# An attention and expert layer on one core: finish moved behind the gating product, other PSUM banks, more row and y places

### What is the reference?

```python
xn = layernorm(x)
# attention branch, 16 heads of 16
q = elu(heads(xn @ Wqk + bqk)); kh = q
vh = heads(silu(xn @ Wv + bv)); u = silu(xn @ Wu + bu)
kv = einsum('bhnd,bhne->bhde', kh, vh)          # one 16x16 block per head, summed over a batch's tokens
o = layernorm(einsum('bhnd,bhde->bhne', q, kv), ln_g, ln_b)
attn = (u * o) @ Wo + bo
# expert branch, 8 experts of 512, each token goes to two
w, idx = top_k(softmax(xn @ gate_w.T), 2); w = w / w.sum()
y_e = (silu(xn @ w1_e.T) * (xn @ w3_e.T)) @ w2_e.T
out = x + attn + sum over the two experts of w * y_e
```

### What was edited?

`finish` of a pair stands directly behind `h_mul` in VectorE's queue, ahead of `h_lo`. The second batch's k and v products go to banks 0 and 1, the first batch's stay in 4 and 5; the gate products take 4 and 5, and y takes 0 and 1, so the waits at the start of the second batch, of `hidden` and of the first `down` change. The places for gathered rows go from 8 to 13, those for y from 8 to 16, in other memory. The first drain and the second stay where they were.

```diff
-RING = 8
+EARLY_Y = 5
+RING = 16
-GX = 8
+GX = 13
...
-        ysb = [view(xrow_words, 256 * r, [D]) for r in range(RING)]
-        grow = [xrow_words[:, 256 * RING + 264 * r:256 * RING + 264 * r + D + 2] for r in range(GX)]
+        ysb = [view(area, at, [D]) for at in (0, 256, 3616)] + [view(xrow_words, 256 * r, [D]) for r in range(2)]
+        ysb = ysb + [view(regions, E * WCOLS + 256 * r, [D]) for r in range(RING - EARLY_Y)]
+        grow = [xrow_words[:, 512 + 264 * r:512 + 264 * r + D + 2] for r in range(GX)]
...
-        ps_qv, ps_kv = bank[2:4] + bank[6:8], bank[4:6]
+        ps_qv, ps_kv = bank[2:4] + bank[6:8], (bank[4:6], bank[0:2])
         ps_x, ps_u = ps_qv, bank[0:2]
-        ps_a, ps_b = bank[0:2], bank[2:4]
-        ps_y = bank[4:6]
+        ps_a, ps_b = bank[4:6], bank[2:4]
+        ps_y = bank[0:2]
...
             def y_out(t):
                 act.wait_ge(y_done, t + 1)
                 act.wait_ge(gate_set, t + 1)
+                if t == 2:
+                    for turned in kT_done:
+                        act.wait_ge(turned, 8 * (TT // CH))
+                if t == EARLY_Y:
+                    act.wait_ge(w_lo, 2 * E)
...
                 h_mul(t)
+                if phase(t, 3) is not None:
+                    finish(phase(t, 3))
                 if phase(t, 0) is not None:
                     n_rows(phase(t, 0))
                 h_lo(t)
...
                 if phase(t, 2) is not None:
                     z_lo(phase(t, 2))
-                if phase(t, 3) is not None:
-                    finish(phase(t, 3))
...
                 if t == TB:
-                    pe.wait_ge(kvm_ready, KD)
+                    pe.wait_ge(uT_ready, 2 * NP)
...
                 pe.wait_ge(hl_ready, t + 1)
+                if t == 0:
+                    pe.wait_ge(kvm_ready, KD * BATCHES)
                 wait(pe, y_ready, t - 1)
...
             pe.wait_ge(slot_ready, 4)
-            pe.wait_ge(uT_ready, 2 * NP)
+            pe.wait_ge(kvm_ready, KD)
```

More of the change, by code:

```diff
@@ L878, in kv_blocks @@
                 for c in range(KD):
-                    v.tensor_tensor(kvm[:, c, :], ps_kv[c][:, 0:P], kv_mask[:], ALU.mult
+                    v.tensor_tensor(kvm[:, c, :], ps_kv[b][c][:, 0:P], kv_mask[:], ALU.mult
                                     ).then_inc(kvm_ready, 1)
@@ L1065, in kv @@
                 if t == TB:
-                    pe.wait_ge(kvm_ready, KD)
+                    pe.wait_ge(uT_ready, 2 * NP)
                 for c in range(KD):
-                    last = mm(ps_kv[c][:, 0:P], kv32[r][:, c * P:(c + 1) * P],
+                    last = mm(ps_kv[t // TB][c][:, 0:P], kv32[r][:, c * P:(c + 1) * P],
                               kv32[r][:, D + c * P:D + (c + 1) * P], start=start, stop=stop,
```

### What did one profiled run look like?

How to read it: one execution, slowest core, us unless ns; L and a number is a source line. 1 busy time by engine, 2 the same in 40 slices (tenths; PEclk the granted TensorE clock), 3 DMA queues, 4 the chain that set the end, 5 groups by cost and what they waited for, 6 DMA issues and landing times.

```text
span 319.6 us, 8358 instructions
## 1 busy us (share of the span) xinstructions
PE 254.5 (80%) x3092; PEld 217.9 (68%) x3092; DVE 193.9 (61%) x482; ACT 152.3 (48%) x287; POOL 137.7 (43%) x130
## 2 busy tenths in 40 slices
PE   0329989993958999877979789797789999969940
PEld 0117476642558988775968778696689999969930
DVE  4997899597755678894755758556524333124310
ACT  2967357886656563542435245343432333233320
POOL 5383307600000275454163333562743672668471
PEclk9999899997879999997899799997979999979995
DMA  6999696873832166462334333394652568277442
GB/s 204 419 424 423 223 301 201 186 204 138 261 67 51 36 92 101 61 101 33 52 58 72 58 61 57 52 131 70 95 89 52 85 106 128 38 100 115 60 59 33
DMA packets 43659, 40.72 MB, mean 127 GB/s; under 512 B 31330, under 2 KB 40546, under 8 KB 42436
## 3 DMA queue, kind: packets, MB, share of 16 engines
q0 software_dynamic: 10400, 17.10, 31.7%
q1 hardware_dynamic: 33220, 23.09, 24.8%
HBM read 23.12 MB, written 11.94 MB: 110 GB/s over the span
## 4 chain that ended last, share of the span: by engine, by line
PE 34%; DVE 24%; DMA 15%; issue 11%; ACT 9%; POOLq 3%; POOL 1%; SPq 0%; ACTq 0%; DVEq 0%
PE bank L1146 15%; DMA out<-xrow,to_row 10%; PE bank L1161 7%; PE bank L1200 4%; PE bank L1036 3%; DVE regions L708 3%; ACT regions L503 3%; DMA out<-un 3%; DMA area<-x 3%; ACT regions L577 2%; DVE un L672 2%; DVE regions L917 2%; DVE regions L912 2%; POOLq L433 2%; PE bank L1189 1%
## 5 line engine op out<-in xcount | busy, mean ns | idle before, releaser
L1146 PE MATMUL bank<-regions 128*128 128x128 f16 x1872 | 119.9, 228 | 10.1 <-issue 6.2
L1146 PEld LDWEIGHTS bank<-regions 128*128 x1872 | 115.5, 103 | 14.1 <-issue 13.7
L442 POOL DMA_INDIRECT out<-xrow,to_row x39 | 63.8, 1636 | 98.4 <-DVE gates L906 57.8
L421 POOL DMA_INDIRECT xrow<-halves,from_row x39 | 43.5, 1116 | 55.1 <-DVE gates L906 33.7
L577 ACT ACTIVATE regions<-regions 128x512 f16<-128x512 f32 x39 | 24.6, 630 | 87.4 <-PE bank L1161 59.3
L1161 PE MATMUL bank<-regions 128*128 x468 | 58.5, 276 | 0.2 <-DVE regions L917 0.2
L917 DVE TENSOR_TENSOR regions<-regions 128x512 f16<-128x512 f32 x39 | 27.0, 693 | 50.7 <-ACT regions L577 50.7
L1161 PEld LDWEIGHTS bank<-regions 128*128 128x128 f16 x468 | 45.1, 99 | 5.8 <-DVE regions L917 0.5
L912 DVE SCALAR_TENSOR_TENSOR regions<-bank,regions 128x512 f32<-128x512 f32 x39 | 26.9, 690 | 25.7 <-PE bank L1146 22.5
L572 ACT ACTIVATE regions<-bank 128x512 f32<-128x512 f32 x39 | 23.1, 593 | 19.4 <-PE bank L1146 19.4
L708 DVE SCALAR_TENSOR_TENSOR regions<-regions 128x1536 f16<-128x1536 f32 x16 | 28.0, 1752 | 0.0
(11 more groups left out here) (147 smaller groups left out, 300.8 us busy)
## 6 DMA issues: line engine op xcount, KB each, us to landing
regions<-wexp SPq DMA_DIRECT2D x8, 1536.0 KB, 16.2
halves<-xrow POOLq DMA_DIRECT2D x2, 1032.0 KB, 9.2
out<-un POOLq DMA_DIRECT2D x8, 256.0 KB, 6.8
area<-x SPq DMA_DIRECT2D x2, 768.0 KB, 7.7
regions<-wattn SPq DMA_DIRECT2D x1, 1032.0 KB, 10.6
xrow<-halves,from_row POOLq DMA_INDIRECT x39, 3.3
regions<-xrow SPq DMA_TRANSPOSE x39, 3.1
out<-xrow,to_row POOLq DMA_INDIRECT x39
```

The lines of the kernel that those rows point to most:

```text
L421: g.indirect_dma_start(grow[t % GX], None, halves, bass.IndirectOffsetOnAxis(ap=from_row[:, t:t + 1], axis=0)).then_inc(gathered[t % GX], 16)
L442: g.indirect_dma_start(out, bass.IndirectOffsetOnAxis(ap=to_row[:, t:t + 1], axis=0), ysb[t % RING], None, compute_op=ALU.add).then_inc(y_ ...
L1146: last = mm(banks[t % 2][:, c * P:(c + 1) * P], block_of(e, w, at, P), xg[t % XG][:, KD * d + k, :], start=(k == 0 and n == 0), stop=(k == ...
```

### What were the times without the change?

| | before |
|---|---|
| measured, median of 3 (lowest to highest) | 322.82 us (320.55 to 324.17) |
| the profiled execution: time, span | 321.39 us, 319.6 us |
| mean granted TensorE clock | 0.933 |
| PE busy | 254.5 us (80%) |
| DVE (VectorE) busy | 193.9 us (61%) |
| ACT (ScalarE) busy | 152.3 us (48%) |
| POOL (GpSimd) busy | 137.7 us (43%) |
| chain that ended last | PE 34%, DVE 24%, DMA 15%, issue 11%, ACT 9% |
| PE busy and clock, 64 to 92 us | 19.79 us of 28, 0.88 |
| PE busy and clock, 92 to 142 us | 44.97 us of 50, 0.97 |
| PE busy and clock, 142 to 242 us | 84.02 us of 100, 0.91 |
| PE busy and clock, 262 to 290 us | 25.18 us of 28, 0.94 |

### What was expected?

TensorE's program order was taken to set the pace in the pairs from 142 to 242 us, with finish queued late on VectorE. Savings of 10 + 3 + 3 + 2 = 18 us took 322.8 to about 304.5 us, range 297 to 312.

### Did it help?

Faster: a run takes 8.0% less time than it did.

The kernel with the change takes 297.09 us (median of 4, 296.95 to 297.55), the one before on the same chip 323.5 us (median of 4, 320.55 to 324.68). The ratio is 0.920, with a 95% interval of 0.913 to 0.926: 26 us, or 8%, faster. The profiled execution took 297.55 us, with a span of 295.8 us.

The account below looks back on a forecast made before the run.

Parts of the forecast that it names:

- the four terms: Savings across the kernel: 10 us of waiting for finish, 3 for slow products, 3 for the banks, 2 at the end.
- the places for y: At the end: the copy of y waits for a place; 16 places remove this, within the 2 us for all places.
- Waiting for finish: In the pairs, 142 to 242 us: TensorE idles 11.4 us ahead of seven turns; moving finish takes back 10 us.
- the clock: In the pairs: four slow gate and up stretches after gaps cost about 6 us; fewer gaps spare about half, 3 us.
- the banks: Second batch's k and v product: its 5.0 us wait for VectorE's mask goes with other banks, counted as 3 us.
- the places: At the end: 16 and 13 places remove the y copy's and TensorE's waits, putting gathers ahead of the drain: 2 us.
- The adds after the drain: At the end: they stay serial, 3.59 us for one to land, so the end is not freed further.
- The way to a slower time: In the pairs: VectorE waits for eight projections, h_lo slips, 2.5 us each, 20 us in all, giving 325 us; slower 0.02.

### Why was the prediction right, and which terms were off?

The time was forecast at 304.5 us, in a range of 297 to 312 us; it came to 297.09 us, and that it lies inside the range by 0.09 us is luck. (The terms, 18 us off 322.8, give 304.8.) The direction was right, and each of the four terms took away what it was said to, but for the places for y; their sizes were off. Waiting for finish brought less than its 10 us; the clock, the banks and the places brought more than their 3, 3 and 2. The gain was 26 us and not 18.

- **The main cause is the move of finish.** It was said that TensorE's turn of a pair waits for finish, the VectorE step that empties the shared bank; that finish stood in VectorE's queue behind h_lo, the low half of the gated product, and with it behind the down product of an earlier tile; and that it needs only the projection. This is what runs showed. With finish alone put back the changed kernel took 311.74 us instead of 297.09, and TensorE waited 11.4 us for it again, as before the change; with finish alone moved the old kernel went from 322.1 to 308.99 us. So 13 to 15 of the 26 us hang on this one move, against 13 us forecast (10 for the wait, 3 for the clock).
- **But the split inside it was wrong.** "I take back 10 us" of the 11.4 us of waiting was too much. At full clock the projections of the old kernel are 12.90 us apart (159.07 to 171.97 us), those of the changed kernel 11.75 us (153.16 to 164.91 us), so a pair gains 1.15 us, 8 us for seven; TensorE's idle time from the first projection to the last falls by 7.9 us. The prediction counted nothing that would hold TensorE up next. The runs show it: TensorE now waits 8.7 us for z_lo, the low half that VectorE makes ahead of the projection, where it waited 1.9 us before. In the pairs the chain that ended last now runs through VectorE's and ScalarE's steps up to z_lo.
- **The clock was worth twice the 3 us that were counted.** In the old kernel four gate and up products of a tile took 4.05 to 4.47 us, others 2.84; within one of them, from 151.2 to 152.8 us, the granted clock was 0.50, the lower of the two levels (1.2 GHz). It was said that four such slow products cost about 6 us and that fewer gaps would spare half of it; the half was the step that failed. After the change no slow product is left in this stretch and the clock is 1.00. The old kernel with nothing added but 20 spare matmuls in the gap ahead of each turn went from 319.8 to 313.2 us with its turns no closer together (12.88 us): 6.6 us for the clock alone. The Trainium skill, page "TensorE: Matmul & The Clock Gate", section "HAM oscillation — how this bites in real kernels", describes a kernel whose matmul bursts are separated by waits for DMA, each longer than the gaps here, and in which every such wait drops the clock, so that the next burst starts cold. The trace agrees that a burst behind a wait can start at the lower clock, with 4.47 us instead of 2.84; it shows this behind a gap of only 1.53 us, and not behind every one.
- **The places for gathered rows were worth 5.9 us, not 2.** With 8 row and 8 y places the changed kernel took 302.98 us; with 13 row and 8 y places 297.38 us (on another chip), with no wait for a gathered tile left in the profile and a stretch from the last projection to the end only 0.6 us longer than with 13 and 16. So the row places carry the gain; that the y places remove a stall that costs time was not borne out, though the copy of y stood in the old chain. The 2 us came from the old kernel's one wait of 2.6 us. With 8 places the quicker kernel waits 5.3 us, as its tiles are used up faster while the gathers stand behind the second drain in GpSimd's queue, and it pays a product of 4.34 us on top (granted clock 0.63 from 263 to 266 us). With 13 places no gather is left behind the second drain, and TensorE runs to its end without such a wait.
- **The banks were worth more than 3 us.** With the old banks the changed kernel took 302.99 us, 5.9 us more. The first product of a tile starts 2.7 us later there, much as forecast: of the 5.0 us that the second batch's k and v product waited for VectorE's mask, a part turned into a longer wait for ScalarE (2.7 to 5.4 us). What the forecast had at nothing is the rest of a lag of 5.6 us at the end: 1.65 us in the first pair, at a granted clock of 0.87 instead of 1.00, and 1.5 us behind TensorE's last product. Why the clock falls there stays open.
- The adds after the drain were said to stay serial, so that the end would not be freed further. They no longer set it in the changed kernel, whose chain is TensorE alone from 215 to 281 us. The margin is small: with finish or the banks put back, the chain of the end runs through the adds and the drain again.
- The way to a slower time, VectorE waiting for eight projections at 2.5 us each, did not come: VectorE does wait, 6.6 us in eight waits, 0.85 us in the pair at 153 us, but finish starts at 154.68 us, as the projection ends (154.64 us), and the low half behind it still comes two tiles ahead of its product.

Put back one at a time, finish costs 14.6 us, the places 5.9 and the banks 5.9, 26.4 us in all, and the whole change brings 26.4 us (323.5 less 297.09). That these agree to a tenth is chance: the kernel before takes 319.8 to 323.5 us from chip to chip, and by the ratios to it the three cost 15.6, 7.2 and 6.7 us, 29.5 in all. The parts account for the gain within some 4 us, and nothing large is left over.

### What carries over to other kernels?

Where an engine's queue holds a step that frees a shared bank, look at what the steps ahead of it wait for: a step that is ready early but queued behind a later release holds the bank back on every round. Moving it brings back at most that wait: here 8 of 11.4 us, as the next release came soon behind it. Price a gap on TensorE with the slower matmuls that follow it in the rows, not with its length alone; here the clock was worth 6.6 us and the wait 8 us. When a stage is made faster, count again how far ahead its inputs are fetched: eight places meant waits of 2.6 us before, and would have meant 5.3 us after.

### What was not expected of the hardware?

Adding work made the kernel faster: 160 matmuls of 128x128 in TensorE's gaps cut the time by 2.1% (319.8 to 313.2 us). Behind gaps of 1.53 us, with one of 0.43 to 0.52 us close behind, the clock fell, but not every time: with finish put back, two of six gaps of 1.53 us were followed by a product of 4.47 us and four by one of 2.84 us. What decides between the two was not tested.
